# Scatters spread between weight loads, a norm step put between gathers, the second layer's final sum moved, and the end fetched from two queues

### Which function is being tuned?

```python
def graph_attention(X, adj, mask, Wqk, Wv):                 # block 1
    q, k = jnp.split(X @ Wqk, 2, axis=-1)
    agg = jnp.einsum('bij,bjd->bid', adj, k * mask[:, :, None])
    w = inv_scale * mask * jnp.einsum('bid,bid->bi', q, agg)
    return jax.nn.softmax(w, axis=1)[:, :, None] * (X @ Wv)

def top2_ffn(xt, wg, bg, w1, w3, w2):                       # block 2: 8192 tokens, 8 experts of width 512
    scores = jax.nn.softmax(xt @ wg + bg, axis=-1)
    routing_weights, selected_experts = _sparsemixer_eval(scores, E)
    comb = ...                                              # a token's weight for each expert, 0 but for its two
    for e in range(E):
        out = out + comb[:, e:e + 1] * ((gelu(xt @ w1[e]) * (xt @ w3[e])) @ w2[e])

def gcn(x, adj, W1, b1, W2, b2, W3, b3):                    # block 3
    x = jax.nn.relu(_gcn_layer(x, adj, W1, b1))             # adj @ (x @ W) + b
    x = jax.nn.relu(_gcn_layer(x, adj, W2, b2))
    return _gcn_layer(x, adj, W3, b3)

def graph_expert(x, Wg, bg, We, be):                        # block 4: one of 16 experts per graph
    scores = jax.nn.softmax(jnp.mean(x, axis=1) @ Wg + bg, axis=-1)
    idx = jnp.argmax(scores, axis=-1)
    return gate[:, :, None] * (jnp.einsum('bsd,bdo->bso', x, We[idx]) + be[idx][:, None, :])

x = x + graph_attention(_layernorm(x), adj, nodemask, ...)
x = x + top2_ffn(_layernorm(x), ...)
x = x + gcn(_layernorm(x), adj, ...)
x = x + graph_expert(_layernorm(x), ...)
```

### What was edited?

Ahead of each of the loads of experts 2 to 7 GpSimd now scatters 9, 6, 7, 6, 4 and 4 tiles, and none is left for after them. The first norm step of the third stage stands after the second group's first two tiles of gathers, ahead of its last two. In the third stage's loop VectorE does `finish` of the first pair ahead of the third convolution's bias, not after `graph_pick`. For the last group the expert weights and bias rows of pair 0 are loaded by SyncE and those of pair 1 by ScalarE, each pair's bias has its own semaphore, the pairs are stored apart, and TensorE does the last group's transposes and logits ahead of the expert matmuls of the group before it. In the first stage the softmax subtracts the maximum as the bias of ScalarE's exponential, which also gives the sum; ScalarE, not VectorE, multiplies by the reciprocal. Some semaphores are merged (left out below, as are declarations).

```diff
         SCATTER_FROM = 7
         UNITS = (3, 3, 3, 3, 4, 4, 4, 4, 0)
-        TILES_BEFORE_LOAD = (6, 5, 5, 4, 4, 0)
+        TILES_BEFORE_LOAD = (9, 6, 7, 6, 4, 4)
         ROUTE_AT = (4, 8, 14)
...
             return t[ds(g * (GT * P), GT * P), :].rearrange("(j p) n -> p j n", p=P)
 
+
+        def load_experts(eng, g, pairs, held):
+
+            eng.wait_ge(picked, g.n + 1)
+            eng.sem_inc(held, 1)
+            wait(eng, out_mm, 2 * (g.n - 1))
+            wait(eng, out_done, g.n - 1)
+            eng.sem_inc(held, 1)
+            graphs = [(j, b) for pair in pairs for j in (2 * pair, 2 * pair + 1) for b in range(2)]
+            experts = []
+            for j, b in graphs:
+                q = 2 * j + b
+                experts.append(eng.value_load(pick_i[q:q + 1, g.slot:g.slot + 1], min_val=0, max_val=E1 - 1))
+                eng.dma_start(we_sb[:, g.slot, j, b].rearrange("p k n -> p (k n)"),
+                              we[ds(experts[-1], 1), :, :].rearrange("e p n -> p (e n)")
+                              ).then_inc(we_in[g.slot][j // 2], 16)
+            for e, (j, b) in zip(experts, graphs):
+                eng.dma_start(beg[g.slot][b * NODES:(b + 1) * NODES, j],
+                              be[ds(e, 1), :].to_broadcast([NODES, D])).then_inc(beg_in[g.slot][j // 2], 16)
 
...
 
             def load_we(g):
-                sp.wait_ge(picked, g.n + 1)
-                sp.sem_inc(sp_held, 1)
-                wait(sp, out_mm, 2 * (g.n - 1))
-                wait(sp, out_done, g.n - 1)
-                sp.sem_inc(sp_held, 1)
-                graphs = [(j, b) for j in range(GT) for b in range(2)]
-                experts = []
-                for j, b in graphs:
-                    q = 2 * j + b
-                    experts.append(sp.value_load(pick_i[q:q + 1, g.slot:g.slot + 1], min_val=0, max_val=E1 - 1))
-                    sp.dma_start(we_sb[:, g.slot, j, b].rearrange("p k n -> p (k n)"),
-                                 we[ds(experts[-1], 1), :, :].rearrange("e p n -> p (e n)")
-                                 ).then_inc(we_in[g.slot][j // 2], 16)
-                for e, (j, b) in zip(experts, graphs):
-                    sp.dma_start(beg[g.slot][b * NODES:(b + 1) * NODES, j],
-                                 be[ds(e, 1), :].to_broadcast([NODES, D])).then_inc(beg_in[g.slot], 16)
+                load_experts(sp, g, (0, 1), sp_held)
 
...
             straight4(12, GROUPS - 2, stage_c(True, True, True, True))
             straight4(GROUPS - 2, GROUPS - 1, stage_c(False, True, True, True))
-            straight4(GROUPS - 1, GROUPS + 1, stage_c(False, False, True, True))
-            straight4(GROUPS + 1, GROUPS + 2, stage_c(False, False, False, True))
+            straight4(GROUPS - 1, GROUPS, stage_c(False, False, True, True))
+            last, prior = At4(GROUPS // 4, 0, -1), At4(GROUPS // 4, 0, -2)
+            load_experts(sp, last, (0,), sp_held)
+            store_out(prior)
+            for pair in range(2):
+                sp.wait_ge(out_done, GROUPS + pair)
+                sp.dma_start(tokens4(out, last.n)[:, 2 * pair:2 * pair + 2],
+                             outc[:, last.slot, 2 * pair:2 * pair + 2]).then_inc(out_out[last.slot], 16)
             for s in range(2):
-                sp.wait_ge(out_out[s], 16 * GROUPS // 2)
+                sp.wait_ge(out_out[s], 16 * (GROUPS // 2 + (s == last.slot)))
             for s in range(2):
...
             for q, tiles in zip(range(2, E0), TILES_BEFORE_LOAD):
                 for unit in range(unit, unit + tiles):
+                    if unit == CHUNK_T0[3]:
+                        pool.wait_ge(routed, 4)
                     scatter(unit // GT, unit % GT)
                 unit += 1 if tiles else 0
                 prepare(q, q, q % 2)
-            assert unit == CHUNK_T0[3]
-            pool.wait_ge(routed, 4)
+            assert unit > CHUNK_T0[3]
             for unit in range(unit, TILES):
                 scatter(unit // GT, unit % GT)
             for q in (E0, E0 + 1):
                 prepare(q, q - E0, q % 2)
 
 
-            def gather_y(g):
+            def gather_slots(g):
 
...
                 pool.wait_ge(slots_copied, GROUPS + g.n + 1)
                 pool.sem_inc(pool_held, 1)
-                for j in range(GT):
+
+            def gather_rows(g, tiles):
+                for j in tiles:
                     for c in range(2):
                         at = slot_now[:, g.slot, 2 * j + c:2 * j + c + 1].bitcast(U32)
                         pool.indirect_dma_start(yg[:, g.slot, j, c], None, ys_dram,
                                                 IndirectOffsetOnAxis(ap=at, axis=0)).then_inc(yg_in[g.slot], 16)
+
+            def gather_y(g):
+                gather_slots(g)
+                gather_rows(g, range(GT))
 
...
                 pool.wait_ge(ys_out[s], last[s])
                 pool.sem_inc(pool_held, 1)
-            for par in range(2):
-                gather_y(At4(0, par))
+            gather_y(At4(0, 0))
+            gather_slots(At4(0, 1))
+            gather_rows(At4(0, 1), range(0, 2))
             norm2(At4(0, 0))
+            gather_rows(At4(0, 1), range(2, GT))
             straight4(0, 4, stage_c(True, True, True))
...
             def exp_w(g):
                 act.wait_ge(w_sub_done, g + 1)
-                act.activation(w_exp[:, :, :], w_sub[:, :, :], ACT.Exp).then_inc(w_exp_done, 1)
+                wait(act, w_rcp_done, g)
+                for b in range(2):
+                    act.activation(w_exp[:, b], bank[7][0:GT, b * NODES:(b + 1) * NODES], ACT.Exp, bias=w_neg[:, b:b + 1],
+                                   accum_out=w_sum[:, b:b + 1]).then_inc(w_exp_done, 1)
+
+            def prob(g):
+                act.wait_ge(w_rcp_done, g + 1)
+                wait(act, p_mm, g)
+                for b in range(2):
+                    act.activation(w_prob[:, b], w_exp[:, b], ACT.Copy, scale=w_rcp[:, b:b + 1]).then_inc(w_prob_done, 1)
 
...
                     exp_w(g - 1)
                 copy_zv(GT * g + 2)
+                if g >= 1:
+                    prob(g - 1)
                 if g + 1 < GROUPS:
...
 
             exp_w(GROUPS - 1)
+            prob(GROUPS - 1)
             route_exp_of(2, 2)
...
             straight4(GROUPS - 1, GROUPS, stage_c(False, True, True))
             straight4(GROUPS, GROUPS + 1, stage_c(False, False, True))
+            load_experts(act, At4(GROUPS // 4, 0, -1), (1,), act_held)
 
...
 
             def p_to_columns(g):
-                pe.wait_ge(w_prob_done, g + 1)
+                pe.wait_ge(w_prob_done, 2 * (g + 1))
                 pe.matmul(bank[7][:, P:P + GT], w_prob[:, :, :].rearrange("j g n -> j (g n)"),
...
             straight4(2, 4, stage_c(True, True, True))
             looped4(pe, 4, GROUPS, stage_c(True, True, True))
-            straight4(GROUPS, GROUPS + 1, stage_c(False, True, True))
-            straight4(GROUPS + 1, GROUPS + 2, stage_c(False, False, True))
+            last, prior = At4(GROUPS // 4, 0, -1), At4(GROUPS // 4, 0, -2)
+            spread_gate(prior)
+            n3_transposes(last)
+            graph_logits(last)
+            graph_expert(prior, 0)
+            graph_expert(prior, 1)
+            spread_gate(last)
+            graph_expert(last, 0)
+            graph_expert(last, 1)
 
...
                 dve.tensor_reduce(w_max[:, :], rows, AX.X, ALU.max).then_inc(w_max_done, 1)
                 dve.wait_ge(w_max_done, g + 1)
-                dve.tensor_tensor(w_sub[:, :, :], rows, w_max[:, :].unsqueeze(2).to_broadcast([GT, 2, NODES]),
-                                  ALU.subtract).then_inc(w_sub_done, 1)
-
-            def prob(g):
-                dve.wait_ge(w_exp_done, g + 1)
-                dve.tensor_reduce(w_sum[:, :], w_exp[:, :, :], AX.X, ALU.add).then_inc(w_sum_done, 1)
-                dve.wait_ge(w_sum_done, g + 1)
+                dve.tensor_scalar(w_neg[:, :], w_max[:, :], -1.0, None, ALU.mult).then_inc(w_sub_done, 1)
+
+            def one_over_sum(g):
+                dve.wait_ge(w_exp_done, 2 * (g + 1))
                 dve.reciprocal(w_rcp[:, :], w_sum[:, :]).then_inc(w_rcp_done, 1)
-                dve.wait_ge(w_rcp_done, g + 1)
-                dve.tensor_tensor(w_prob[:, :, :], w_exp[:, :, :],
-                                  w_rcp[:, :].unsqueeze(2).to_broadcast([GT, 2, NODES]), ALU.mult
-                                  ).then_inc(w_prob_done, 1)
 
...
                 dot_w(GT * g)
                 if g >= 1:
-                    prob(g - 1)
+                    one_over_sum(g - 1)
                 if g + 2 < GROUPS:
...
             sub_max(GROUPS - 1)
             stats_x1(GROUPS - 2)
-            prob(GROUPS - 1)
+            one_over_sum(GROUPS - 1)
             add_x1(GROUPS - 1)
...
                 dve.tensor_copy(gate[:, g.slot], bank[4][:, E1:E1 + GT]).then_inc(gate_taken, 1)
 
-            def finish(g, pair):
+            def finish(g, pair, last=False):
```

(53 more changed lines are left out.)

### What did one profiled run look like?

One profiled execution on the slowest core, in us unless ns is written; L12 is line 12 of the kernel. 1 busy time (PEld: TensorE's weight loads), 2 busy tenths in 40 slices (PEclk: granted clock), 3 DMA queues, 4 the chain that ended last, 5 costly groups with the idle time before them and its releaser, 6 DMA issues.

```text
span 1355.9 us, 28617 instructions
## 1 busy us (share of the span) xinstructions
PE 1222.5 (90%) x7190; PEld 1031.5 (76%) x7191; DVE 789.8 (58%) x2154; ACT 533.8 (39%) x1148; POOL 586.5 (43%) x856
## 2 busy tenths in 40 slices
PE   7988885998899969999999999995999998999974
PEld 6766664887788858888888888884777776777762
DVE  2788867677444424444444444443677776878762
ACT  4766654442223313333333333331455454454530
POOL 4556785466565684303303311006445454454310
PEclk9999988999999979999999999997999999999996
DMA  9668664456666656334424431113367776687746
GB/s 299 189 192 263 209 206 158 144 172 187 179 194 206 193 155 217 101 100 147 122 84 141 147 98 58 51 54 105 86 174 195 216 222 186 198 216 204 197 131 164
DMA packets 172363, 222.37 MB, mean 164 GB/s; under 512 B 34177, under 2 KB 131201, under 8 KB 172289
## 3 DMA queue, kind: packets, MB, share of 16 engines
q1 hardware_dynamic: 133632, 129.29, 32.8%
q0 software_dynamic: 38656, 92.30, 22.3%
HBM read 159.00 MB, written 62.52 MB: 163 GB/s over the span
## 4 chain that ended last, share of the span: by engine, by line
PE 50%; DVE 6%; issue 3%; POOL 1%; DMA 1%; ACT 1%; SPq 1%; DVEq 0%; POOLq 0%
PE bank L1132 26%; PE bank L1223 9%; PE bank L1209 5%; PE bank L1261 4%; PE bank L1156 3%; DVE work L1784 2%; PE bank L1124 1%; PE bank L1235 1%; POOL work L760 1%; DVE st L1799 1%; DVE work L1791 1%; ACT xg L953 1%; DVE w_lo L1859 1%; DVE w_lo L1865 1%; SPq L571 0%
## 5 line engine op out<-in xcount | busy, mean ns | idle before, releaser
L889 ACT ACTIVATE hsT_hi<-bank 128x512 fp32r<-128x512 f32 x135 | 80.7, 598 | 371.0 <-PE bank L1156 371.0
L1700 DVE TENSOR_TENSOR work<-bank,work 128x512 f32<-128x512 f32 x135 | 93.3, 691 | 174.3 <-PE bank L1132 87.3
L1223 PE MATMUL bank<-gw_sb,work 128*128 128x256 f32 x768 | 184.9, 388 | 0.0
L1132 PE MATMUL bank<-w_hi,xsT_hi 128*128 x540 | 182.0, 418 | 0.0
L1132 PE MATMUL bank<-w_lo,xsT_hi 128*128 x540 | 170.7, 398 | 0.0
L1132 PE MATMUL bank<-w_hi,xsT_lo 128*128 x540 | 168.5, 393 | 0.0
L1223 PEld LDWEIGHTS bank<-gw_sb,work 128*128 128x128 f32 x768 | 140.5, 191 | 17.3 <-ACT work L948 0.2
L679 POOL TENSOR_TENSOR w_lo<-work,w_hi 128x256 fp32r<-128x256 f32 x192 | 134.8, 733 | 38.2 <-issue 38.2
L760 POOL DMA_INDIRECT work<-ys_dram,slot_now x128 | 125.9, 984 | 49.2 <-issue 36.0
L646 POOL DMA_INDIRECT xs_dram<-xg,slot_now x128 | 126.7, 990 | 38.4 <-issue 32.5
L670 POOL DMA_DIRECT2D w_hi<-in_w x48 | 35.6, 759 | 248.6 <-PE bank L1132 248.6
(11 more groups left out here) (187 smaller groups left out, 2275.1 us busy)
## 6 DMA issues: line engine op xcount, KB each, us to landing
work<-in_we SPq DMA_DIRECT2D x128, 256.0 KB, 2.9
work<-in_w POOLq DMA_DIRECT2D x48, 512.0 KB, 6.2
w_hi<-in_w POOLq DMA_DIRECT2D x48, 512.0 KB, 5.6
work<-xs_dram SPq DMA_DIRECT2D x135, 128.0 KB
ys_dram<-work SPq DMA_DIRECT2D x135, 128.0 KB
work<-in_x SPq DMA_DIRECT2D x16, 512.0 KB, 6.6
x_dram<-work SPq DMA_DIRECT2D x16, 512.0 KB, 3.0
n_dram<-work SPq DMA_DIRECT2D x16, 512.0 KB, 3.7
```

Of the source, the lines that this page charges most:

```text
L889: act.activation(hsT_hi[:, i.slot], bank[0][:, :], ACT.Copy).then_inc(hsT_hi_ready, 1)
L1132: mm = pe.matmul(to, a[:, k * P:(k + 1) * P], w[:, ds(w_columns + k * n, n)], start=(a is hi and w is w_hi and k == 0), stop=(a is lo and ...
L1223: mm = pe.matmul(bank[2 + pair][:, j * D:(j + 1) * D], hT[:, 2 * pair + j, k], gw_sb[:, layer, k], start=(k == 0), stop=(k == KD - 1))
L1700: dve.tensor_tensor(h_sb[:, i.slot], bank[4 + i.slot][:, :], g_sb[:, i.slot], ALU.mult).then_inc(h_done, 1)
```

### What were the times without the change?

| | |
|---|---|
| median of 3 runs | 1357.08 us (1353.16 to 1357.68) |
| the profiled execution's own time | 1357.81 us |
| its span | 1355.9 us |
| granted TensorE clock, mean of the span | 0.964 |
| TensorE (matmul) busy | 1222.5 us, 90% |
| VectorE busy | 789.8 us, 58% |
| ScalarE busy | 533.8 us, 39% |
| GpSimd busy | 586.5 us, 43% |
| chain that ended last | TensorE 50%, VectorE 6%, issue 3% of the span |

### What happened to the run time?

New time over old: 0.9745, so faster.

| | before | after |
|---|---|---|
| median | 1356.25 us (1353.16 to 1357.68, 4 runs) | 1322.55 us (1317.06 to 1322.90, 4 runs) |
| span of the profiled execution | 1355.9 us | 1321.2 us |
| granted TensorE clock, mean | 0.964 | 0.973 |
| TensorE (matmul) busy | 1222.5 us, 90% | 1214.2 us, 92% |
| VectorE busy | 789.8 us | 779.9 us |

The ratio is 0.9745, with a 95% interval of 0.9714 to 0.9776: 33.7 us less by the medians, 34.7 by the spans.

What follows compares the result with a forecast made beforehand. TensorE was taken to bound the kernel wherever it is kept fed, so holes in its work were counted: 15 + 3 + 5 + 8 + 3 = 34 us, 1357 - 34 = 1323 us, range 1311 to 1338.

Steps and rivals of the forecast that it cites:

- the expert layer: At the split between the layer's two parts: scatters ending earlier fill TensorE's hole from 485 to 505 us, 15 us.
- the first norm: Ahead of the graph convolutions: the norm step, standing behind sixteen gathers though its statistics are ready, goes first, 3 us.
- the loop: Steady third-stage groups: VectorE's final sum falls into a hole, bias add starts earlier, about 0.4 us per group, 5 us.
- the first stage: Softmax: VectorE loses three small steps per group, ScalarE gains about as much; TensorE waits for w_col and w_prob, 3 us.
- the end: Last group: earlier last logits and a final sum no longer waiting for bias rows, together 8 us.
- logits that come earlier: Last group: two expert matmuls no longer stand ahead of its logits, 3 us.
- two queues: Last group: final sum, which waited for bias rows until 1349.33 us, can end about 5 us earlier.

### Why was the prediction right, and where a term missed?

The kernel took 1322.55 us where 1323 was forecast: 33.7 us less, against a sum of 34. The total agrees better than its terms do, and part of that is luck: their errors cancel. In the two traces the expert layer (15 forecast, 16.6 measured), the first norm (3, 3.6) and the loop (5, 7.3) gave more, the first stage (3, 1.9) and the end (8, 5.3) less.

**The main cause: the scatters' place ahead of the weight loads.** Alone in the kernel before, the new counts (9, 6, 7, 6, 4, 4 tiles ahead of the loads of experts 2 to 7, in place of 6, 5, 5, 4, 4, 0) gave 1340.43 us against 1356.45, ratio 0.9879 (0.9858 to 0.9900): 16.0 of the 33.7 us. The old counts put back in the kernel after gave 1333.37 us, and the expert layer took 699.8 us again, not 683.1. In the kernel before, 12 tiles were scattered behind the last expert's load, and TensorE waited 13.1 us for the rows of item 49, the first item of the layer's second part. TensorE's waits on those rows in the expert layer (total, times, longest), before and after:

```profile
PE bank L1124 <- DMA work<-xs_dram: 15.8, 2, 13.1
```

```profile
PE bank L1153 <- DMA work<-xs_dram: 2.5, 1, 2.5
```

The granted clock fell to 0.50 (1.2 GHz) while TensorE waited (485 to 505 us), and behind that the slice from 505 to 515 us still shows 59 matmul pieces at 0.89. I had sized this at 15 us from the missing matmuls of the two slices of the wait; the layer became 16.6 us shorter, and those 6 missing pieces (65 in a full slice) are 0.9 us of the difference. It was right to count missing matmuls and not the wait alone. I had the scatters end some 40 us earlier; they end 55.2 us earlier. I also expected the fuller batches to fit into the idle time before each load, and they do. A run with all 12 late tiles in one batch ahead of the last load shows what happens where it does not fit: TensorE waited 4.0 us for weights, the layer took 690.7 us, not 683.1, and the kernel 1326.03 us. So 9.0 of the layer's 16.6 us come from having the scatters over in time, and 7.6 from spreading them.

**The first norm step ahead of the last four gathers.** In the kernel before GpSimd issued all sixteen gathers of two groups first, and the step began 3.54 us after its statistics were there. Forecast 3 us, measured 3.6: the stretch from the expert layer's last copy to the first convolution took 11.5 or 11.6 us, not 15.1, in all six executions that have it. The forecast said that the step goes first; twelve gathers still stand ahead of it, but GpSimd is done with them before the statistics come and idles 1.57 us. No run changed this alone.

**The final sum in a hole of VectorE.** The direction held, the size was too small: 5 us forecast, 7.3 measured in the loop. I had counted only 0.4 us per group, the second pair of tiles being the limit (six for fifteen groups, forecast as five); a steady group went from 23.07 to 22.53 us. With the sum alone put back to where it was, the loop took 346.8 us, not 339.3, and the kernel 1327.34 us, 4.8 to 6.0 more than the two medians with the sum moved. In the loop before, a group's bias add came right behind VectorE's own earlier work; after, VectorE waits 0.62 us there for TensorE's product. The first bias adds of the last group, before (both pairs of tiles in one row) and after:

```profile
1296.85 1.29 DVE L1784 TENSOR_TENSOR work<-bank,gb_sb 128x512 f32<-128x512 f32 x2 [0.23 <-DVE spread L1844]
```

```profile
1266.20 0.69 DVE L1813 TENSOR_TENSOR work<-bank,gb_sb 128x512 f32<-128x512 f32 x1 [0.62 <-PE bank L1252]
```

**The first stage.** Forecast 3 us; the two traces differ by 1.9, but behind the start the gain is larger. From the third to the fifteenth group (at TensorE's matmul on `w_col`, the scores), executions with the old softmax took 159.3 and 160.2 us, six with the new one 154.1 to 155.0, about 5 us less. The start varies: in the profiled execution of the kernel after, the first to the third group took 26.6 us, in the five others with the same code 22.6 to 24.2, and that hid part of the term. VectorE lost three small steps per group and got a smaller one, the negation. From 40 to 220 us TensorE's waits for the scores fell from 14.4 us to 8.0, those for the probabilities, which now come from ScalarE, rose from 6.9 to 9.8. How this makes 5 us is not shown: no run took the softmax alone, and some semaphores of the stage were merged with it.

**The end: the step that failed.** I forecast 8 us: 3 from logits that come earlier and 5 from two queues. Up to the last picked experts 4.3 us were gained, but only 2.2 of them without the moved sum: with the sum put back that stretch took 36.8 us, against 39.0 in the kernel before and 34.7 in the kernel after. So the logits gave somewhat less than the 3, and the sum 2.1 us more than its loop shows. From the picks to the end only 1.0 us was gained. That the sum can end 5 us earlier took for granted that the one queue's issuing sets the time. It did issue 16 transfers in 13.4 us in the kernel before:

```profile
1330.71 0.14 DVE L1837 CAST pick_i<-lg_s 8x1 int32<-8x1 f32 x1
...
1331.92 8.33 SPq L572 DMA_DIRECT2D work<-in_we  x8
...
1338.20 3.68 PE L1261 MATMUL bank<-work 128*64 128x256 f32 x16 [3.88 <-DMA work<-in_we]
...
1340.43 5.09 SPq L576 DMA_DIRECT2D beg<-in_be  x8
```

But the weights and bias rows are some 2.6 MB (8 transfers of 256 KB and 8 of 64 KB), and with two queues the transfers themselves bound: from 1302 to 1308 us the DMA engines were busy at a share of 1.06 to 1.08 and moved 360 to 400 GB/s.

```profile
1302.00:1304.00 2.00, 0.00 (x0) 0.00 (x0) 0.69 (x1) 0.00 (x0) 0.00 (x0) 1.00 1.08 389
1304.00:1306.00 2.00, 0.00 (x0) 0.00 (x0) 0.95 (x3) 0.00 (x0) 0.00 (x0) 0.74 1.06 400
1306.00:1308.00 2.00, 0.00 (x0) 0.00 (x0) 0.00 (x0) 0.00 (x0) 0.00 (x0) 0.50 1.06 360
```

These are slices of the kernel after; the last two numbers of a row are the DMA share and GB/s. The two queues' transfers mix, so that the weights of the first pair come as late as those of the second, 14.2 us behind the picks (7.5 before), and TensorE does 5.6 us of matmuls after that, the first of them still at a granted clock of 0.50 (1.2 GHz). In the five traces with two queues these matmuls took 5.1 to 6.5 us and the stretch from the picks 22.2 to 24.7. With everything on one queue again it took 24.9 us: half of the matmuls was done early, and the bias rows came last. The kernel took 1321.87 us then, beside 1321.38 for two at the same time: no difference outside the intervals. The Trainium skill states this rule (DMA: Bandwidth & Descriptors, "Issuing engines are not separate DMA queues"): transfers of all issuing engines run on the same 16 DMA engines and interleave, and several issuing engines save only the time to initiate them. The trace agrees: the end became 1.0 us of 25.2 shorter.

A second reason took part of it: SyncE was still issuing the bias rows of the group before and a store, so it came to the last weights 3.5 us behind the picks (1.2 us before). Picks that come earlier find that queue occupied. Where the picks came 2.1 us later in their stretch, with the final sum put back, SyncE started 1.9 us behind them and the rest took 22.2 us, not 24.2; so 1.5 to 2 us of the sum's gain were lost again here.

### What carries over to other kernels?

Where one queue holds both background work and loads that another engine waits for, put the background work into the idle time ahead of each load, batch by batch, and check two deadlines: the consumer of the background work, and the consumer of each load behind it. Here both were visible in the profile, as idle time before each weight load (2 to 14 us) and as one wait of 13.1 us. Before splitting a burst of transfers over two queues, look at the DMA share in that burst: a queue that issues at 1.05 us for 256 KB already asks for some 250 GB/s, and two of them met a limit near 400; then the order in which the pieces land matters more than how fast they are asked for.

### What did the runs show that I had not expected?

- The ninth group of the third stage takes 25.0 to 29.5 us in all eight traces, where its neighbours take 22.5 to 23.3. VectorE stands 3.6 to 4.5 us there in front of its bias add with no releaser in the profile ("issue"), and TensorE waits behind it. The group is where VectorE's loop body of four groups begins its second pass, and in all eight traces one or two packets of 8 KB of an instruction queue (q14) fall into that wait. So the fetch of instructions is a candidate; the cause was not tested.
- One program's first stage ended between 223.6 and 228.4 us in six profiled executions with the same first-stage code, while two medians of the kernel after agree within 1.2 us (1322.55 and 1321.38). A term of 2 to 5 us can't be read from the ends of two traces alone; stretches that begin after the start are steadier (154.1 to 155.0 us).
- A DMA share above 1 appears (1.08 at 389 GB/s, but also 1.04 at 302 GB/s); I read it as full. So the share, and not the GB/s, tells whether there is room left.
